# Causal attention on two pairs of score banks and one shared bank, and local attention that mixes fp32 probabilities: one change to a three-stage transformer kernel

## The chip, the cores and the metric

The kernel runs on one core of one Trainium2 chip, as one program. TensorE (PE) does matmuls and transposes, VectorE (DVE) and ScalarE (ACT) empty its PSUM banks and do the elementwise work, GpSimd (POOL) does side work, SyncE (SP) issues most DMAs. PSUM has eight banks of 128 partitions x 512 fp32 numbers. The metric is the device time of one execution, in microseconds (us).

## The reference

Input x is 8 x 1024 x 256 in fp32. Three stages follow each other:

```python
# 1: causal attention, 16 heads of 16, q and k layer-normed per head
q = _layernorm((x @ Wq.T).reshape(N, L, H, D).transpose(0, 2, 1, 3), gq, bq)   # k alike, v plain
attn = softmax(where(causal, einsum('nhld,nhmd->nhlm', q, k), NEG))
x = _layernorm(x + (attn @ v).reshape(N, L, EMB) @ Wo.T + bo)
# 2: two layers of local attention, 8 heads of 64, window 128
q, k, v = split(shift_token(x) @ wqkv, 3)
q, k = rotary_xpos(l2norm(q) * qs, l2norm(k) * ksc)
x = x + local_attention(q, k, v) @ wo     # each row sees its own and the block of 128 before
#    each followed by a gated MLP
a, g = split(layernorm(shift_token(x)) @ w1 + b1, 2)
x = x + (a * gelu(g)) @ w2 + b2
# 3: a last residual and layer norm
```

## The kernel before

**Causal stage** (`causal_attention`, lines 33 to 795). For each of 8 batches there are 4 groups of 4 heads, and each group is a loop of 24 iterations `v` (r = v // 2 a piece of work, p = v % 2 a pair of heads). An iteration on PE is: `scores` (queries by keys, into the two banks `S`, only to find each row's maximum), `scores_t` (the same product turned, with the maximum of the group before already folded in, into the two banks `ST`), on even v `values` (fp32 probabilities times values into bank `O`), and then one of the inserted uses: turns of q, k and of the maxima (`turn_pair`, at the v of `TURN_AT`), turns of the output (`turn_out`), the projections of the group after the next (`PROJ_AT`), and for some groups the turn and output projection of the batch before (`FT_AT`, `FO_AT`) or the turn of the next x (`XT_AT`). DVE reduces each `S` to maxima (`maximum`, L666), ACT exponentiates each `ST` into `a_pT` (`expo`, L546). Before each `scores` PE waits for the maximum of the iteration before (`max_ok`, n*PR + v + 1), since there is one pair `S`. The inserted uses have three banks: `XP` for projections and finishing, `XA` for turned stacks that ACT takes, `XD` for those that DVE takes. A turned stack is a pair: one half into `XD`, one into `XA`, in the same iteration. The order of everything is written out by hand.

**Local stage** (`local_layers`, L797 on). Two layers, each a loop over 64 tiles of 128 rows. For each tile and each half of the heads (hf, four heads): `scores` into the four-head tile `S`; `maximum` on DVE (L1591, L1594); `expo` on ACT (L1398), which also sums each row with an accumulator; `turn_p` on PE (L1243), eight transposes of `l_prob` into two banks `T`; ACT copies `T` rounded to fp32r (`p_hi`, L1406) and DVE writes the rest (`p_lo`, L1599); `mix` (L1259) multiplies both with the values, which are also split into a high and a low part (L1423 on ACT, L1585 on DVE): for each head and each of its two key blocks one matmul of `pT_hi` by 128 columns (both parts of v) and one of `pT_lo` by 64. ACT copies the low half of the output out (`out_lo`, L1411), DVE adds the high half (L1608) and multiplies by the reciprocal of the row's sum (`normalise`, L1606 to L1612). Between these stand the projections, norms, rotations and stacks of the next tile: on DVE the rotation of q (L1564 to L1569) follows the q projection (L1204), and then come the residual, the norms of k, `p_lo` of the first half, the maximum of the second. The MLP and the last norm are not touched.

What fp32r is: 4-byte operands that PE takes at its reduced precision in one matmul, where plain fp32 operands take more than one pass.

## Time and profile before

| | us |
|---|---|
| time, median of 3 runs | 5509.97 (5504.06 to 5513.26) |
| the profiled execution | 5514.73 |
| its span, first to last instruction | 5513.1 |
| causal stage, main loop (76 to 1846) | 1770 |
| its tail and the load of the local stage's weights (1846 to 1987) | 141 |
| local attention, layer 0 (1987 to 3243) and 1 (3712 to 4957) | 1256 and 1245 |
| MLPs, weights between the layers, last norm | the rest |

The page gives the span's busy shares, a picture in 40 slices, the chain that ended last, and groups of instructions. The views used below are the windows (busy time and granted clock of a stretch), the waits (who waited for whom), the table of groups by form, and timelines (instructions in order; in brackets the idle time before one and what ended it). Ends of matmuls are modelled, so distances between starts are surer than durations. The clock is given as a share of 2.4 GHz; in single microseconds it is 1.00 or 0.50 (1.2 GHz) apart from the ones in which it changes.

### The profile page before, as it was taken

Reading aid. Unit: us, or ns where it says so; the run is one execution under the profiler, and the core shown is the slowest. Engines: PE = TensorE matmul, PEld = TensorE weight load, DVE = VectorE, ACT = ScalarE, POOL = GpSimd, SP = SyncE. Lnnn points to the kernel's source line nnn. Section 1 sums busy time; section 2 is a strip of 40 time slices with the busy share of each in tenths; the row PEclk is TensorE's granted clock in tenths of the full one; section 3 lists DMA queues with packets and bytes.
Section 4 is the critical chain, followed back from the end, with each engine's and each line's share of the span. In section 5 each row is a group of like instructions: output and inputs, shape, how many; then the busy total and the mean of one; then the engine's idle time right before and its main releaser. Section 6 shows DMA issues by size and latency. Waiting matters only on the chain.

```text
span 5513.1 us, 102444 instructions
## 1 busy us (share of the span) xinstructions
PE 4783.2 (87%) x35500; PEld 3765.1 (68%) x35500; DVE 3751.1 (68%) x7027; ACT 3000.5 (54%) x6311; POOL 2285.6 (41%) x1480
## 2 busy tenths in 40 slices
PE   5888888888888769999999989969999999998992
PEld 4555555555555358888888878858888888887882
DVE  4666656666666368888888855557888888884557
ACT  3555555555555346676666643326666766663330
POOL 5334344434343134444444434434444444443442
PEclk8998999999989779999999989989999999999996
DMA  1000000000000010000000011120000000001116
GB/s 59 24 2 24 24 2 24 6 20 24 2 25 16 8 58 18 18 17 17 17 17 17 17 35 50 48 69 17 17 17 17 17 19 17 17 15 45 53 48 211
DMA packets 153124, 160.42 MB, mean 29 GB/s; under 512 B 10268, under 2 KB 143415, under 8 KB 152759
## 3 DMA queue, kind: packets, MB, share of 16 engines
q1 hardware_dynamic: 147990, 139.45, 8.0%
q10 hardware_dynamic: 4896, 17.83, 1.0%
q8 instruction: 146, 2.39, 0.2%
q14 instruction: 92, 0.75, 0.0%
HBM read 102.42 MB, written 54.82 MB: 29 GB/s over the span
## 4 chain that ended last, share of the span: by engine, by line
PE 41%; DVE 11%; issue 7%; ACT 4%; DMA 1%; DVEq 1%; POOL 0%; ACTq 0%; SPq 0%; POOLq 0%
PE l_F L1204 12%; PE l_F L1333 5%; PE l_T L1333 5%; PE l_O L1259 4%; PE l_T L1243 3%; DVE l_mx L1591 3%; DVE l_qd L1569 3%; PE l_S L1344 2%; PE l_F L1222 2%; PE l_S L1233 2%; ACT l_prob L1398 2%; DVE l_pT_lo L1599 2%; ACT l_pT_hi L1406 1%; PE l_F L1344 1%; PE l_O L1344 1%
## 5 line engine op out<-in xcount | busy, mean ns | idle before, releaser
L666 DVE TENSOR_REDUCE a_pm<-a_S 128x2 f32<-128x1024 f32 (+3 forms) x768 | 735.5, 958 | 473.1 <-PE a_S L337 326.6
L546 ACT ACTIVATE a_pT<-a_ST 128x1024 f32<-128x1024 f32 (+3 forms) x792 | 642.7, 811 | 639.1 <-PE a_ST L337 419.1
L1398 ACT ACTIVATE l_prob<-l_S,l_mx,l_rn 128x256 f32<-128x256 f32 x1024 | 567.0, 567 | 187.9 <-DVE l_mx L1594 187.9
L1122 POOL TENSOR_TENSOR l_ta<-l_kc,l_tab 128x512 f32<-128x512 f32 x130 | 168.1, 1293 | 1108.4 <-ACT l_kc L1379 1108.4
L348 PE MATMUL a_S<-a_kT,a_qT 48*128 48x512 f32 (+3 forms) x1536 | 354.3, 457 | 216.6 <-DVE a_pm L666 194.0
L348 PEld LDWEIGHTS a_S<-a_kT,a_qT 48*128 48x128 f32 x1536 | 152.7, 194 | 514.4 <-DVE a_pm L666 366.6
L1259 PE MATMUL l_O<-l_v,l_pT_hi 128*128 128x128 f32 x2048 | 476.7, 294 | 21.4 <-DVE l_pT_lo L1599 15.6
L1243 PE MATMUL l_T<-l_ident,l_prob 128*128 128x128 f32 x2048 | 331.1, 300 | 171.7 <-ACT l_prob L1398 171.7
L1599 DVE TENSOR_TENSOR l_pT_lo<-l_T,l_pT_hi 128x512 fp32r<-128x512 f32 x512 | 342.1, 689 | 173.9 <-ACT l_pT_hi L1406 168.1
L227 POOL TENSOR_TENSOR a_qk_sq<-a_qk 128x1024 f32<-128x1024 f32 x34 | 64.4, 1895 | 951.6 <-ACT a_vals L526 951.6
L1158 POOL TENSOR_TENSOR m_hid_lo<-m_hid,m_hid_hi 128x512 fp32r<-128x512 f32 x192 | 250.0, 1302 | 498.2 <-ACT m_hid_hi L1480 498.0
L1243 PEld LDWEIGHTS l_T<-l_ident,l_prob 128*128 128x128 f32 x2048 | 263.0, 154 | 220.2 <-ACT l_prob L1398 189.7
L241 POOL TENSOR_TENSOR a_st<-a_st,a_half 128x64 f32<-128x64 f32 x33 | 348.5, 10561 | 114.4 <-DVE a_st L649 113.2
L373 PE MATMUL a_O<-a_pT,a_vals 128*32 128x512 f32 (+3 forms) x3176 | 387.4, 563 | 0.5 <-ACT a_pT L546 0.5
L1233 PE MATMUL l_S<-l_k_hi,l_q_st 128*128 128x256 f32 x1024 | 373.1, 365 | 0.0
L1406 ACT ACTIVATE l_pT_hi<-l_T 128x512 fp32r<-128x512 f32 x512 | 291.1, 594 | 144.1 <-PE l_T L1243 144.1
L1204 PE MATMUL l_F<-l_wq_hi,l_hT_hi 128*128 128x512 f32 x780 | 365.1, 468 | 5.0 <-DVE l_hT_lo L1534 4.7
L1259 PE MATMUL l_O<-l_v,l_pT_lo 128*128 128x64 f32 x2048 | 366.3, 261 | 0.0
L1259 PEld LDWEIGHTS l_O<-l_v,l_pT_hi 128*128 128x128 f32 x2048 | 330.4, 191 | 49.5 <-issue 47.9
L361 PE MATMUL a_ST<-a_qmT,a_kT 64*128 64x512 f32 (+3 forms) x1584 | 344.6, 430 | 12.7 <-ACT a_pT L546 12.2
L1204 PE MATMUL l_F<-l_wq_lo,l_hT_hi 128*128 128x512 f32 x780 | 345.8, 443 | 0.0
L1204 PE MATMUL l_F<-l_wq_hi,l_hT_lo 128*128 128x512 f32 x780 | 344.0, 441 | 0.0
(267 smaller groups left out, 14471.6 us busy)
## 6 DMA issues: line engine op xcount, KB each, us to landing
m_x<-states SPq DMA_DIRECT2D x34, 512.0 KB, 4.0
l_xt<-states SPq DMA_DIRECT2D x130, 128.0 KB, 2.1
states<-l_yb SPq DMA_DIRECT2D x130, 128.0 KB, 1.7
states<-m_y SPq DMA_DIRECT2D x32, 512.0 KB, 2.9
a_xr<-x SPq DMA_DIRECT2D x9, 1024.0 KB, 5.6
a_xb<-x SPq DMA_DIRECT2D x9, 1024.0 KB, 7.6
states<-a_xr SPq DMA_DIRECT2D x9, 1024.0 KB, 4.4
f_y<-states ACTq DMA_DIRECT2D x18, 512.0 KB, 4.7
```

What stands on the lines that cost most here:

```text
L241: pool.tensor_tensor(st[:, 2, :], st[:, 1, :], half[:, :], ALU.pow).then_inc(rstd_ok, 1)
L348: mm = pe.matmul(S[:, h, 0:k1 - k0], qT[a:a + SR, p, i * P:(i + 1) * P], kT[slot][a:a + SR, p, k0:k1], start=True, stop=not diagonal)
L373: mm = pe.matmul(O[VW * j:VW * (j + 1), q0:BANK], vals[:, g, kt, j, :], pT[:, r % NP, j, q0:BANK], start=(kt == 0), stop=(kt == (c + 1) * ...
L546: act.activation(pT[:, r % NP, 2 * p:2 * p + 2, q0:BANK], ST[:, :, q0:BANK], ACT.Exp).then_inc(exp_ok, 1)
L666: dve.tensor_reduce(pm[:, 2 * p:2 * p + 2, at:at + 1], S[:, :, 0:k1 - k0], AX.X, ALU.max, negate=True).then_inc(max_ok, 1)
L1204: mm = pe.matmul(FP[s][:, :], a[:, k, :], w[:, k, s * W:(s + 1) * W], start=(z == 0), stop=(z == len(ops) - 1))
L1233: pe.matmul(S[:, h, :], q_st[:, hh, :], kk[:, hh].rearrange("p a n -> p (a n)"), start=(z == 0), stop=False)
L1243: tr = pe.transpose(T[:, c, z * P:(z + 1) * P], prob[:, hf * HH + h, s, :], ident[:, :])
L1259: mm = pe.matmul(O[:, 2 * h * D:(2 * h + n) * D], a[:, hf, h, s, :], vs[:, s, hh, 0:n, :].rearrange("p a d -> p (a d)"), start=(z == 0), s ...
L1333: mm = pe.matmul(dst[0:r, :], w[:, c, off + k * P:off + k * P + r], a[:, c, :], start=(z == 0), stop=(z == len(ops) - 1))
L1398: e = act.activation(prob[:, hh].rearrange("p a n -> p (a n)"), S[:, hh % HH, :], ACT.Exp, bias=mx[:, 1, hh:hh + 1], scale=rn[:, v, hh:hh ...
L1599: dve.tensor_tensor(pT_lo[:, hf, 2 * c:2 * c + 2].rearrange("p h s n -> p (h s n)"), T[:, c, :], pT_hi[:, hf, 2 * c:2 * c + 2].rearrange(" ...
```

## The change

In the causal stage the eight banks are shared out anew. `S` becomes two pairs, used in turn by even and odd v, so `scores` of v waits for the maximum of v - 2 (`max_ok` starts at 2). `XP`, `XA` and `XD` become one bank `X`. All inserted uses stand in a table `PLAN`, one for each v at most; each waits for the release of the use before it (`before`, `released`). A turned stack is now two uses: the half for ACT ("a") at v, the half for DVE ("d") at v + 1. Projections stand at v = 13 to 16, the sums of squares on DVE at 20 and 22 rather than 22 and 23. In the last, score-free pass two of the four output blocks are finished within the loop.

In the local stage probabilities and values stay fp32. `turn_p` is as before; ACT copies the first bank of `T` and DVE the second, once each, into `l_pT`. The values are copied once and get a column of ones, so a matmul gives 64 output columns and the row's sum; `mix` is two fp32 matmuls of 65 columns for a head. The accumulator of the exponential, `p_hi`/`p_lo`, `values_lo`, `out_lo` and the add of the halves are gone; `normalise` reads sum and output from PSUM.

```diff
-        XP, XA, XD = ps("a_XP", [P, BANK]), ps("a_XA", [P, BANK]), ps("a_XD", [P, BANK])
-        S = ps("a_S", [P, 2, BANK])
+        X = ps("a_X", [P, BANK])
+        S = [ps(f"a_S{i}", [P, 2, BANK]) for i in range(2)]
...
-        TURN_AT = {1: "q1", 3: "k1", 5: "m1", 11: "m0", 20: "q0", 22: "k0"}
-        OUT1_AT, OUT0_AT = 7, 12
+        BASE = {0: "q1a", 1: "q1d", 2: "k1a", 3: "k1d", 4: "m1a", 5: "m1d", 6: "o1", 10: "m0a", 11: "m0d", 12: "o0",
+                13: "p0", 14: "p1", 15: "p2", 16: "p3", 18: "q0a", 19: "q0d", 20: "k0a", 21: "k0d"}
+        PLAN = [{**BASE, 17: "t0", 22: "f0", 23: "t1"}, {**BASE, 7: "f1", 8: "t2", 9: "f2", 17: "t3", 22: "f3"},
+                {**BASE, 7: "x0", 8: "x1", 9: "x2", 12: "x3", 17: "o0"}, BASE]
...
-        PROJ_AT = (13, 15, 17, 19)
-        XT_AT = (5, 7, 9, 11)
-        FT_AT = (0, 3, 8, 11)
-        FO_AT = (2, 5, 10, 13)
...
+        def before(v, g, n, b):
+
+            earlier = [u for u in sorted(PLAN[g]) if u < v]
+            if earlier:
+                return released(PLAN[g][earlier[-1]], n, b)
+            return released(PLAN[g - 1][max(PLAN[g - 1])], n - 1, b if g else b - 1)
...
-            dve.nop().then_inc(max_ok, 1)
+            dve.nop().then_inc(max_ok, 2)
...
-        vs = keep("l_v", [P, 2, H, 2, D], F32R)
+        vs = keep("l_v", [P, 2, H, D + 1], F32)
...
                     for h in range(HH):
                         if h % 2 == 0:
-                            pe.wait_ge(pT_lo_ok, 4 * t + 2 * hf + h // 2 + 1)
+                            pe.wait_ge((pT_act, pT_dve)[h // 2], 2 * t + hf + 1)
                         hh = hf * HH + h
 
-                        ops = ((pT_hi, 2, 0), (pT_lo, 1, 0), (pT_lo, 1, 1), (pT_hi, 2, 1))
-                        for z, (a, n, s) in enumerate(ops):
-                            mm = pe.matmul(O[:, 2 * h * D:(2 * h + n) * D], a[:, hf, h, s, :],
-                                           vs[:, s, hh, 0:n, :].rearrange("p a d -> p (a d)"),
-                                           start=(z == 0), stop=(z == len(ops) - 1))
+                        for s in range(2):
+                            mm = pe.matmul(O[:, h * (D + 1):(h + 1) * (D + 1)], pT[:, hf, h, s, :], vs[:, s, hh, :],
+                                           start=(s == 0), stop=(s == 1))
...
                         e = act.activation(prob[:, hh].rearrange("p a n -> p (a n)"), S[:, hh % HH, :], ACT.Exp,
-                                           bias=mx[:, 1, hh:hh + 1], scale=rn[:, v, hh:hh + 1],
-                                           accum_out=mx[:, 2, hh:hh + 1])
+                                           bias=mx[:, 1, hh:hh + 1], scale=rn[:, v, hh:hh + 1])
...
-                def p_lo(t, hf):
-                    for c in range(2):
-                        dve.wait_ge(pT_hi_ok, 4 * t + 2 * hf + c + 1)
-                        dve.tensor_tensor(pT_lo[:, hf, 2 * c:2 * c + 2].rearrange("p h s n -> p (h s n)"), T[:, c, :],
-                                          pT_hi[:, hf, 2 * c:2 * c + 2].rearrange("p h s n -> p (h s n)").bitcast(F32),
-                                          ALU.subtract).then_inc(pT_lo_ok, 1)
+                def p_taken(t, hf):
+                    dve.wait_ge(pT_done, 4 * t + 2 * hf + 2)
+                    dve.tensor_copy(pT[:, hf, 2:4].rearrange("p h s n -> p (h s n)"), T[:, 1, :]).then_inc(pT_dve, 1)
```

Where it moves instructions, first in the causal stage on PE, iterations v = 1 and the scores of v = 2. Before:

```order
L348 MATMUL a_S<-a_kT,a_qT 128x128 [waits a_max_ok]
L348 MATMUL a_S<-a_kT,a_qT 128x128
L337 MATMUL a_S<-a_mask_b,a_ident_b 128x128 x4
L357 REGISTER_ALU
L361 MATMUL a_ST<-a_qmT,a_kT 128x512 [waits a_exp_ok]
L361 MATMUL a_ST<-a_qmT,a_kT 128x512
L337 MATMUL a_ST<-a_mask_b,a_ident_b 128x128 x4
L317 MATMUL a_XD<-a_ident,a_part_q 128x128 [waits a_xd_ok]
L317 MATMUL a_XD<-a_ident,a_part_q 128x128 x3
L317 MATMUL a_XA<-a_ident,a_part_q 128x128 [waits a_xa_ok]
L317 MATMUL a_XA<-a_ident,a_part_q 128x128 x3
L348 MATMUL a_S<-a_kT,a_qT 128x256 [waits a_max_ok]
```

After, from the inserted use of v = 0 to the scores of v = 2:

```order
L332 MATMUL a_X<-a_ident,a_part_q 128x128 [waits a_xd_ok]
L332 MATMUL a_X<-a_ident,a_part_q 128x128 x3
L352 MATMUL a_S<-a_kT,a_qT 128x128 [waits a_max_ok]
L352 MATMUL a_S<-a_kT,a_qT 128x128
L340 MATMUL a_S<-a_mask_b,a_ident_b 128x128 x4
L361 REGISTER_ALU
L365 MATMUL a_ST<-a_qmT,a_kT 128x512 [waits a_exp_ok]
L365 MATMUL a_ST<-a_qmT,a_kT 128x512
L340 MATMUL a_ST<-a_mask_b,a_ident_b 128x128 x4
L440 REGISTER_ALU
L332 MATMUL a_X<-a_ident,a_part_q 128x128 [waits a_xa_ok]
L332 MATMUL a_X<-a_ident,a_part_q 128x128 x3
```

The first half of the stack moved up by one iteration, and the second half, once behind DVE's release of another bank, now waits for ACT's copy of the first (`a_xa_ok`).

Second, the local stage on DVE, from the residual of a tile to the scaled maximum of its second half. Before:

```order
L1548 TENSOR_TENSOR l_yb<-l_O,l_xt 128x256 [waits l_d_y0]
L1554 TENSOR_REDUCE l_ss<-l_sq 128x8 [waits l_k_sq_ok]
L1556 TENSOR_SCALAR l_ss<-l_ss 128x8 [waits l_k_sum_ok]
L1598 ISA
L1599 TENSOR_TENSOR l_pT_lo<-l_T,l_pT_hi 128x512 [waits l_pT_hi_ok]
L1598 REGISTER_ALU
L1599 TENSOR_TENSOR l_pT_lo<-l_T,l_pT_hi 128x512 [waits l_pT_hi_ok]
L1590 REGISTER_ALU
L1591 TENSOR_REDUCE l_mx<-l_S 128x4 [waits l_s_done]
L1594 TENSOR_TENSOR l_mx<-l_mx,l_rn 128x4 [waits l_m_ok,l_q_rn_ok]
```

After:

```order
L1530 TENSOR_TENSOR l_yb<-l_O,l_xt 128x256 [waits l_d_y0]
L1536 TENSOR_REDUCE l_ss<-l_sq 128x8 [waits l_k_sq_ok]
L1538 TENSOR_SCALAR l_ss<-l_ss 128x8 [waits l_k_sum_ok]
L1574 ISA
L1575 COPY l_pT<-l_T 128x512 [waits l_pT_done]
L1567 REGISTER_ALU
L1568 TENSOR_REDUCE l_mx<-l_S 128x4 [waits l_s_done]
L1571 TENSOR_TENSOR l_mx<-l_mx,l_rn 128x4 [waits l_m_ok,l_q_rn_ok]
```

One copy that waits for PE stands where two subtractions stood that waited for ACT. Third, the mix of the first half on PE, after:

```order
L1252 MATMUL l_O<-l_v,l_pT 128x65 [waits l_pT_act]
L1252 MATMUL l_O<-l_v,l_pT 128x65 x3
L1252 MATMUL l_O<-l_v,l_pT 128x65 [waits l_pT_dve]
L1252 MATMUL l_O<-l_v,l_pT 128x65 x3
L1234 REGISTER_ALU
L1237 MATMUL l_T<-l_ident,l_prob 128x128 [waits l_exp_ok]
```

Eight matmuls stand where sixteen stood, in the same place between the stacks and the next transposes of probabilities.

## Rows read from the trace of the kernel before

**Rows 1.** Page, part 1: busy us, share of the span, instructions of each engine.

```profile
PE 4783.2 (87%) x35500; PEld 3765.1 (68%) x35500; DVE 3751.1 (68%) x7027; ACT 3000.5 (54%) x6311; POOL 2285.6 (41%) x1480
```

**Rows 2.** Windows, stages and two short stretches: busy us (x instructions) per engine, TensorE clock, DMA, GB/s.

```profile
76.00:1846.00 1770.00, 1544.70 (x14188) 935.65 (x14188) 1098.22 (x1637) 926.96 (x1405) 723.87 (x256) 0.91 0.05 15
1050.00:1060.00 10.00, 9.21 (x83) 5.83 (x81) 5.01 (x8) 4.71 (x8) 0.00 (x0) 1.00 0.00 1
1846.00:1987.00 141.00, 67.53 (x364) 39.45 (x362) 46.72 (x84) 32.88 (x47) 16.16 (x15) 0.58 0.17 54
1987.00:3243.00 1256.00, 1139.47 (x7937) 1020.32 (x7935) 1017.57 (x1943) 851.98 (x2176) 555.63 (x450) 0.94 0.06 18
3712.00:4957.00 1245.00, 1141.51 (x7937) 1021.61 (x7936) 1015.08 (x1924) 854.32 (x2180) 559.30 (x455) 0.94 0.06 17
4531.00:4533.00 2.00, 2.00 (x7) 1.62 (x6) 1.51 (x6) 1.63 (x5) 1.64 (x1) 0.50 0.00 0
```

**Rows 3.** PE's waits in 76:1846; the narrowest score matmuls in the table by form.

```profile
PE a_S L348 <- DVE a_pm L666: 194.0, 217, 2.1
...
L348 PE MATMUL a_S<-a_kT,a_qT 48*128 48x128 f32 x256 | 51.5, 399 | 111.1 <-DVE a_pm L666 90.9 <-issue 19.5 <-ACT a_kT L538 0.8
```

**Rows 4.** PE's longest wait in 1987:3243, layer 0 of the local stage.

```profile
PE l_T L1243 <- ACT l_prob L1398: 85.9, 64, 1.3
```

**Rows 5.** Timeline of PE, local tiles: start us, duration us, instruction, idle before.

```profile
4512.14 0.66 PE L1243 MATMUL l_T<-l_ident,l_prob 128*128 128x128 f32 x4 [1.34 <-ACT l_prob L1398]
...
4518.83 0.60 PE L1268 MATMUL l_T<-l_ident,l_osb 128*128 128x128 f32 x4
...
4523.48 1.03 PE L1243 MATMUL l_T<-l_ident,l_prob 128*128 128x128 f32 x8
...
4526.99 0.30 PE L1259 MATMUL l_O<-l_v,l_pT_hi 128*128 128x128 f32 x1
...
4530.31 0.95 PE L1243 MATMUL l_T<-l_ident,l_prob 128*128 128x128 f32 x4 [1.34 <-ACT l_prob L1398]
```

**Rows 6.** Timeline of DVE, the tile from 4518.83 on.

```profile
4522.51 0.69 DVE L1564 TENSOR_TENSOR l_ta<-l_F,l_tab 128x512 f32<-128x512 f32 x1 [0.87 <-PE l_F L1204]
...
4526.15 1.29 DVE L1599 TENSOR_TENSOR l_pT_lo<-l_T,l_pT_hi 128x512 fp32r<-128x512 f32 x2
4527.36 1.22 DVE L1591 TENSOR_REDUCE l_mx<-l_S 128x4 f32<-128x1024 f32 x1
```

**Rows 7.** Timeline of ACT: the same tile, after the maximum.

```profile
4529.05 0.56 ACT L1398 ACTIVATE l_prob<-l_S,l_mx,l_rn 128x256 f32<-128x256 f32 x1 [1.47 <-DVE l_mx L1594]
...
4529.61 0.55 ACT L1398 ACTIVATE l_prob<-l_S,l_mx,l_rn 128x256 f32<-128x256 f32 x1
```

**Rows 8.** Weight loads by tile and in the timeline; eight fp32 records of the causal stage.

```profile
L373 PEld LDWEIGHTS a_O<-a_pT,a_vals x3176: 106/109/156, 74.3 to 1891.3; 128*32 128x32 f32 x199
...
4527.29 0.30 PEld L1259 LDWEIGHTS l_O<-l_v,l_pT_hi 128*128 128x128 f32 x2
...
4527.73 0.30 PEld L1259 LDWEIGHTS l_O<-l_v,l_pT_hi 128*128 128x128 f32 x2
...
1002.37 1.06 PE L373 MATMUL a_O<-a_pT,a_vals 128*32 128x512 f32 x8
1003.36 0.44 PE L348 MATMUL a_S<-a_kT,a_qT 48*128 48x384 f32 x2
```

**Rows 9.** Timelines of PE and ACT in the causal stage: scores, turned scores, one copy.

```profile
1008.22 0.50 PE L348 MATMUL a_S<-a_kT,a_qT 48*128 48x512 f32 x2
...
1010.04 0.49 PE L348 MATMUL a_S<-a_kT,a_qT 48*128 48x512 f32 x2 [1.08 <-DVE a_pm L666]
...
1859.26 0.50 PE L361 MATMUL a_ST<-a_qmT,a_kT 64*128 64x512 f32 x2 [0.82 <-ACT a_pT L546]
1860.88 0.51 PE L361 MATMUL a_ST<-a_qmT,a_kT 64*128 64x512 f32 x2 [1.12 <-ACT a_pT L546]
...
1008.32 0.60 ACT L538 ACTIVATE a_qT<-a_XA 128x512 fp32r<-128x512 f32 x1 [1.20 <-PE a_XA L317]
```

More of the change, by code:

```diff
@@ L418, in _ @@
             pe.wait_ge(part_lo, 2)
-            turn_half(part[0], 0, 1, XD).then_inc(xd_done, 1)
-            turn_half(part[0], 0, 0, XA).then_inc(xa_done, 1)
-            pe.wait_ge(xd_ok, 1)
-            turn_half(part_k, 0, 1, XD).then_inc(xd_done, 1)
-            pe.wait_ge(xa_ok, 1)
-            turn_half(part_k, 0, 0, XA).then_inc(xa_done, 1)
+            for z in range(4):
+                turn_half((part[0], part_k)[z // 2], 0, z % 2, Z[z])
             with pe.Fori(0, B) as b:
@@ L453, in _ @@
-                        if v == OUT1_AT:
-                            turn_out(n, 1)
-                        if v == OUT0_AT:
-                            turn_out(n, 0)
-                        if v in TURN_AT:
-                            what = TURN_AT[v]
-                            if what == "m1":
+                        if v not in PLAN[g]:
+                            continue
+                        use = PLAN[g][v]
+                        kind, i = use[0], int(use[1])
+                        pe.wait_ge(*before(v, g, n, b))
@@ L500, in _ @@
-            values(n, R - 1, GROUPS - 1)
-            pe.wait_ge(qkv_ok, (n + 2) * PAIRS)
-            for k in range(2):
-                pe.wait_ge(o_ok, 2 * n + 2)
-                finish_turn(B, k)
-                finish_out(B, k)
-            pe.wait_ge(ot_ok, 2 * n + 3)
-            for ii in range(CH):
-                t = pe.transpose(XD[:, ii * P:(ii + 1) * P], ot[:, 1, ii * P:(ii + 1) * P], ident[:, :])
-            t.then_inc(on_done, 1)
+                    turn_half(part[1], 1, 0, X)
@@ new lines, in _ @@
+                if v == 2:
+                    pe.wait_ge(xa_ok, n * USES + FIRST + 1)
+                    turn_half(part[1], 1, 1, X)
+                if v == 4:
+                    pe.wait_ge(xd_ok, n * USES + FIRST + 1)
+                    turn_out(n, 1)
+                if v == 12:
+                    pe.wait_ge(o_ok, 2 * n + 1)
+                    turn_out(n, 0)
+                if v in (14, 18):
+                    k = (14, 18).index(v)
+                    pe.wait_ge(o_ok, 2 * n + 2)
+                    if k:
+                        pe.wait_ge(res_ok, B * PAIRS + k)
+                    finish_turn(k)
@@ L599, in _ @@
                     out_taken(n, 1)
-                if v == TAIL_M1:
-                    take(n * USES + FIRST, qmT, 1)
+                if v == 1:
+                    take(n * USES + FIRST, qmT, 1, X[:, :])
                 if v == 2 * first_of[1]:
                     out_taken(n, 0)
+                if v in (14, 18):
+                    finish_hi(B, (14, 18).index(v))
             out_taken(n + 1, 1)
-            for k in range(PAIRS):
+            for k in range(2, PAIRS):
                 finish_hi(B, k)
@@ L710, in residual @@
                 rows = xr[:, 2 * k:2 * k + 2, :].rearrange("p i e -> p (i e)")
-                dve.tensor_tensor(rows, XP[:, :], rows, ALU.add).then_inc(res_ok, 1)
+                dve.tensor_tensor(rows, X[:, :], rows, ALU.add).then_inc(res_ok, 1)
             def statistics(b, i):
@@ L769, in _ @@
[L769 to L772 removed]
+                            if v < PR - 2:
+                                statistics(b, v - (PR - TILES))
+                        if kind == "x":
+                            x_lo(b + 1, int(use[1]), X)
+                        if kind in "qkm" and use[2] == "d":
+                            take(n * USES + FIRST + USE[use[0:2]],
+                                 {"q": qT, "k": kT[(g + (use == "k0d")) % 2], "m": qmT}[kind], int(use[1]), X[:, :])
```

278 lines of the change are left out of this document (118 added, 160 removed).

## The prediction

> **What bounds the kernel now.** I read the page's busy shares first, then windows by stage, then PE's waits in each stage, then timelines. PE is busy for 87% of the span, DVE for 68%, ACT for 54% [rows 1], so a change has to shorten PE's work or its waits. The windows split the span: the causal loop takes 1770.0 us with PE busy for 1544.7 at a mean clock of 0.91; the two local layers take 1256 and 1245 us with PE idle for 117 and 103 at 0.94 [rows 2]. The change touches these three, 4271 us, and the causal tail of 141. So two things are lost beside PE's work: its waits, and time at the lower clock level. The second hangs on the first: in a local tile PE stood still until 4530.31 and then ran at 0.50, 1.2 GHz, from 4531 to 4533, while the stretch 1050 to 1060, with 0.8 us of idle time, kept 1.00 [rows 2, 5].
>
> In the causal loop 194.0 of the 225.3 idle us end with a maximum on DVE [rows 3]; half of all (111.1) stand before the narrowest pieces, which come at a group's start and at v = 10 behind wide ones. In a local layer PE's waits are almost one wait: 85.9 us in 64 waits of 1.34 for the exponential of the second half, before its transposes [rows 4, 5].
>
> **Part 1, the local tile.** From one such transpose at 4512.14 to the next at 4530.31 a tile takes 18.17 us at full clock [rows 5]. The mix starts at 4526.99, where it waited 0.16, and lasts 1.8 (below), so without waits the transposes would start at 4528.63, and PE's bare work is 18.17 - 1.68 = 16.5 us (rounded). The mean tile takes (1256 + 1245) / 128 = 19.54 [rows 2], so 1.37 us are lost to the lower clock and small waits.
>
> Mix on PE: sixteen fp32r matmuls become eight fp32 ones. The causal `values` are fp32 with PE, and each of their matmuls stands as two records, each with a load: 3176 of them for 1588 matmuls. A load of 32 columns takes 109 ns; eight records over 512 columns start at 1002.37 and are through at 1003.36, four column groups at a time, so a record streams at about two cycles a column [rows 8]. For 65 columns that is 130 cycles or 54 ns. The mix of before is paced by its 128-column loads instead: four of them in 4527.73 - 4527.29 = 0.44 us, 0.11 each, however few columns follow [rows 8]. Sixteen records of 0.11 us are 1.8 us, what stands there now. Bounds: 54 ns a record if loads were free (-0.9 us a half), and 0.11 + 0.054 = 0.164 if they hide behind nothing (+0.86). I take 0.11, since the fp32r rows, whose load has the same size, show it.
>
> DVE, from the q projection at 4522.51 to the first half's subtractions at 4526.15 nothing changes. The two subtractions take 4527.36 - 4526.15 = 1.21 to the maximum [rows 6], one copy half of that, so the maximum starts at 4526.75, 0.61 sooner. It and the scaling take 1.69 to the exponential at 4529.05 [rows 6, 7], now 4528.45. On ACT two exponentials with accumulator reads take 1.26 to PE's start at 4530.31 [rows 5, 7]. Without the reads the second starts 0.10 before the first's 0.56 is over, as ACT's other instructions do here: 0.46 + 0.56 + 0.05 = 1.07 (bounds: 0.85 if a 256-column exponential were as short as a plain copy, 1.26 if the reads were free). PE gets its data at 4529.52 and is there at 4528.63: a wait of 0.9 remains where 1.68 stood, and the one before the mix goes, as DVE's copy now needs PE alone. The late thing next is the same chain, from q's projection over DVE. The value split, the output's low half and the add are hidden already (PE waits for none of them); they cost and give nothing. The tile comes to 16.5 + 0.9 = 17.4. A wait of 0.9 alone should not bring the lower clock; I leave 0.05 for it. Gain 19.54 - 17.45 = 2.09 us a tile, x 128 = **268 us**. Bounds: 1.25 a tile if the clock stays as it is (160 us), 2.3 (294) with the short exponential.
>
> A rule speaks against this part. The Trainium skill, "FP8 and Floating Point Precision", section TensorE Precision Notes, says that true fp32 is "4 passes through PE array". Two records at two cycles a column are four passes of columns, so the trace agrees on streaming, but it shows two loads and not four. With four loads a matmul a half would take 3.6 us; that is a rival below.
>
> **Part 2, the causal loop.** A group takes 1770 / 32 = 55.3 us. Idle time is 225.3, and each of 217 waits costs PE some 0.17 more between starts than the idle column says (an estimate: in the tile above 1.34 idle are 1.5 from start to start), together 8.2 us a group; the clock costs 0.09 x 55.3 = 5.0; bare work is 42.1.
> What goes: scores need the maximum of the iteration before no longer. With one pair two wide scores start 1010.04 - 1008.22 = 1.82 us apart [rows 9]. What is late next: the turned scores still have one pair of banks, so they start no closer than a wide exponential allows, 1860.88 - 1859.26 = 1.62 in the tail, where there are no scores [rows 9]. A wide pair gains 0.2, not 1.8. Full gain is had where the exponentials are narrow or the maximum comes behind norms: v = 0 and 10, the 111.1 us of [rows 3].
> What comes: one bank for 22 to 25 uses a group. A hand-over costs PE's last transpose to ACT's start (some 0.2, an estimate), the copy of 0.60 [rows 9] and 0.05, 0.85 us. Half "d" at odd v comes 0.7 us (scores and turned scores) after half "a", so it waits 0.15 to 0.65 us at v = 1, 3, 5, 19, 21; projections at 15 and 13 wait 0.3 to 0.4 for ACT's copy and for DVE's normalising. Queued behind each such wait on PE are the next scores, for which DVE waits, but DVE now has a pair in stock.
> Laid out by hand over the 24 iterations of group 3, waits come to: hand-overs 2.1 us, exponential loop (v = 9, 10, 12, 18, with ACT also making the stacks' high parts at v = 10 and 11) 3.1, maxima 1.3: some 6.0 with what groups 1 and 2 add by their finishing turns. That is 2.2 fewer than 8.2. They are spread, most under 1 us, so I take the clock's share from 5.0 to 1.7 (between 0 and 5). A group: 42.1 + 6.0 + 1.7 = 49.8, gain 5.5 x 32 = **176 us**. Bounds: 0 if waits only change their names, 9.3 x 32 = 298 if waits fall to 4 and the clock to 0.
>
> **Part 3, tail.** Two of four output blocks are finished inside the score-free pass, whose turned scores wait 0.82 to 1.12 us for exponentials anyway [rows 9]. Each takes about 6 us now; some are given back as longer iterations: 7 us in all, an estimate between 0 and 12. POOL, SP, the DMAs and the MLPs keep their work and cover.
>
> **Sum.** 268 + 176 + 7 = 451 us. The profiled execution took 5514.7 (span 5513.1), so 5063.6; the median of the runs lies 4.8 lower, and the forecast for it is 5509.97 - 451 = **5059 us**.
>
> **Rivals.**
> - *Loads unhidden.* Each fp32 record costs 0.164. The first half's extra 0.86 falls into the 0.9 wait, the second's counts: +0.86 x 128 = 110 us, 5169. For it: no row shows a 128-column fp32 load. Against: two passes of 32-column loads hide well.
> - *The bank trades waits for waits.* The causal loop gains nothing, as hand-overs and exponentials eat the 2.2 us and the clock stays: 5059 + 176 = 5235. For it: the 1.62 against 1.82. Against: 111.1 us stand where neither binds.
> - *Four loads a matmul, hidden.* A half is 8 x 4 x 0.11 = 3.6, +1.8; 0.9 of the first is covered: 2.7 x 128 = 345, 5404. Against: two records.
> - *Slower.* Four loads that hide behind nothing: a matmul costs 4 x (0.11 + 0.027) = 0.55 us, a half 4.4, +2.6; (1.7 + 2.6) x 128 = 550, 5609. It decides from about 0.5 us a matmul; now 0.22 is spent on the same head and block pair.
> - *All waits go.* Local tiles at 16.6 (376 us), groups at 46 (298), tail 7: 4829. For it: the stretch with little idle time kept its clock at 1.00 [rows 2]. Against: the chain over DVE that leaves 0.9 in each tile.
>
> **How the numbers follow.** Forecast (4990 to 5150) 0.57, loads unhidden 0.10, trade 0.14, four hidden loads 0.08, all waits go 0.06, slower 0.05. The range reaches down over part of the last but one and up over the trade: 4960 to 5270, leaving about 0.19 out. About 0.2% is what a measurement here can tell from no change. Faster by more: 0.94, all cases but the slower one, less 0.01 for what lies between; within: 0.01; slower: 0.05.
>
> **What the changed profile should show.** Local: no wait before the mix, waits before the second half's transposes of about 0.7 in the idle column, x 64 a layer; records of `l_O` 4096 a pair of layers with loads 0.11 apart; clock 0.99 or more; layers near 1117 us. Causal: a loop near 1594, waits for `a_pm` under 50 us, new ones for `a_pT` and for the copies out of `a_X`, clock about 0.97. I am wrong if loads stand over 0.13 apart, if the wait for `l_prob` stays over 1 us, or if the waits for `a_pT` and `a_X` together come near 190 us.

## The result, and the profile after

The changed kernel takes 5295.7 us (median of 4 runs, 5291.19 to 5300.03) where the kernel before takes 5509.36 (5504.06 to 5513.26): a ratio of 0.9613, 95% interval 0.9596 to 0.9629. That is 214 us less, where 451 were forecast; the time lies above the range.

The page of the changed kernel, part 1, answers to [rows 1]; the windows below it (columns as in [rows 2]) are the causal loop, its tail, and the two local layers.

```profile
PE 4664.2 (88%) x35500; PEld 3680.8 (69%) x35500; DVE 3496.9 (66%) x6385; ACT 2724.7 (51%) x4775; POOL 2283.5 (43%) x1482
```

```profile
76.00:1726.00 1650.00, 1516.95 (x14184) 893.95 (x14182) 1066.39 (x1641) 921.32 (x1407) 726.12 (x257) 0.97 0.05 16
1726.00:1854.00 128.00, 56.67 (x358) 34.59 (x355) 44.14 (x80) 32.15 (x46) 13.64 (x16) 0.65 0.18 59
1854.00:3065.00 1211.00, 1098.43 (x7930) 1001.48 (x7928) 904.66 (x1613) 716.81 (x1407) 552.86 (x449) 0.95 0.06 19
3530.00:4743.00 1213.00, 1106.39 (x7941) 1006.73 (x7942) 908.33 (x1610) 721.13 (x1416) 558.74 (x455) 0.95 0.06 17
```

Against [rows 2] the causal loop gained 1770 - 1650 = 120 us (forecast 176), the tail 13 (7), the local layers 45 + 32 = 77 (268). The window of layer 0 before is drawn wider than that of layer 1; from its first maximum to its last each layer gained 37 (1223.5 to 1186.3, and 1223.1 to 1185.8). So most of what is missing is missing in the local stage, and its clock hardly rose, 0.94 to 0.95.

PE's longest wait in layer 0 answers to [rows 4], where it was 85.9 us:

```profile
PE l_T L1237 <- ACT l_prob L1390: 98.8, 64, 1.6
```

DVE lost some 110 us of work a layer (1017.57 to 904.66 busy in the windows above), and PE's wait for the exponential behind it grew. One tile at full clock shows how. First PE, then DVE, ACT and POOL (columns as in [rows 5]):

```profile
4300.10 0.60 PE L1260 MATMUL l_T<-l_ident,l_osb 128*128 128x128 f32 x4
...
4307.98 1.90 PE L1252 MATMUL l_O<-l_v,l_pT 128*128 128x65 f32 x16
4311.41 0.65 PE L1237 MATMUL l_T<-l_ident,l_prob 128*128 128x128 f32 x4 [1.53 <-ACT l_prob L1390]
```

```profile
4301.63 0.16 DVE L1571 TENSOR_TENSOR l_mx<-l_mx,l_rn 128x4 f32<-128x4 f32 x1
...
4307.35 0.68 DVE L1575 COPY l_pT<-l_T 128x512 f32<-128x512 f32 x1
4307.95 1.21 DVE L1568 TENSOR_REDUCE l_mx<-l_S 128x4 f32<-128x1024 f32 x1
4309.26 1.03 DVE L1571 TENSOR_TENSOR l_mx<-l_mx,l_rn 128x4 f32<-128x4 f32 x1
```

```profile
4310.34 1.93 ACT L1390 ACTIVATE l_prob<-l_S,l_mx,l_rn 128x256 f32<-128x256 f32 x4 [1.50 <-DVE l_mx L1571]
```

```profile
4307.52 1.65 POOL L1123 TENSOR_TENSOR l_rn<-l_ss,l_half 128x8 f32<-128x8 f32 x1
4309.24 1.04 POOL L1126 TENSOR_TENSOR l_qd<-l_ta,l_rn 128x512 f32<-128x512 f32 x1
```

The mix is as forecast: sixteen records in under 1.9 us, no wait before it. The maximum starts 0.60 us after the copy, as forecast, and 7.85 us after the turn of the output (4307.95 - 4300.10) where it started 8.53 after it before (4527.36 - 4518.83 [rows 5, 6]): 0.68 sooner, where 0.61 was forecast. But the scaling of the maximum, four numbers a partition, takes 1.03 us here and 0.16 in the first half of the same tile (4301.63). It ends at 4310.29, and POOL's multiply of k, which began 0.02 us before it, ends at 4310.28. The exponential starts 10.24 us after the turn of the output (4310.34 - 4300.10); before it was 4529.05 - 4518.83 = 10.22 [rows 5, 7]. The whole of the 0.68 us was eaten. In the trace of the kernel before, POOL and DVE at the same place (the second DVE line; the first is the same scaling in the tile's first half):

```profile
4527.95 1.04 POOL L1132 TENSOR_TENSOR l_qd<-l_ta,l_rn 128x512 f32<-128x512 f32 x1
```

```profile
4520.88 0.16 DVE L1594 TENSOR_TENSOR l_mx<-l_mx,l_rn 128x4 f32<-128x4 f32 x1
...
4528.68 0.34 DVE L1594 TENSOR_TENSOR l_mx<-l_mx,l_rn 128x4 f32<-128x4 f32 x1
```

There the multiply ended at 4528.99 and the scaling at 4529.02. The trace before already held the two together; it cost only 0.18 us, since DVE arrived late. It is so in every tile: the second half's scaling overlaps the multiply in all 128 of both traces, and takes 0.33 to 0.34 us before and 1.03 to 1.04 after.

PE's waits in the causal loop (76:1726) answer to [rows 3]:

```profile
PE a_ST L365 <- ACT a_pT L536: 53.6, 95, 0.9
PE a_S L352 <- issue: 22.9, 7, 3.7
PE a_X L400 <- DVE a_oT_lo L695: 10.4, 8, 1.3
PE a_X L332 <- DVE a_xT_lo L633: 9.3, 8, 1.2
PE a_X L316 <- DVE a_xT_lo L633: 9.1, 16, 0.8
```

The 194.0 us for `a_pm` are gone. The exponential loop stands for 53.6, the hand-overs of the one bank for some 50 in several rows.

### The profile page after: what moved, and what is told of

Same layout as the page of the kernel before. It is cut to its first block, busy times and chain, and to the rows that moved or that the text cites. A ratio compares the mean times of both kernels' runs of the same rounds, so it can differ in the third digit from the quotient of the medians.

```text
span 5297.0 us, 99651 instructions
## 1 busy us (share of the span) xinstructions
PE 4664.2 (88%) x35500; PEld 3680.8 (69%) x35500; DVE 3496.9 (66%) x6385; ACT 2724.7 (51%) x4775; POOL 2283.5 (43%) x1482
## 4 chain that ended last, share of the span: by engine, by line
PE 43%; DVE 11%; issue 8%; ACT 2%; DMA 1%; POOL 1%; DVEq 1%; SPq 0%; POOLq 0%
PE l_F L1198 12%; PE l_F L1325 5%; PE l_T L1325 5%; PE l_O L1252 4%; PE l_T L1237 3%; DVE l_mx L1568 3%; DVE l_mx L1571 3%; PE l_S L1336 2%; PE l_F L1216 2%; PE l_S L1227 2%; ACT l_prob L1390 1%; DVE l_ss L1536 1%; PE l_F L1336 1%; PE l_O L1336 1%; PE l_S L1229 1%
## 5 line engine op out<-in xcount | busy, mean ns | idle before, releaser
L1390 ACT ACTIVATE l_prob<-l_S,l_mx,l_rn 128x256 f32<-128x256 f32 x1024 | 493.8, 566 | 194.1 <-DVE l_mx L1571 194.1
L1252 PE MATMUL l_O<-l_v,l_pT 128*128 128x65 f32 x4096 | 485.8, 272 | 0.0
L1252 PEld LDWEIGHTS l_O<-l_v,l_pT 128*128 128x128 f32 x4096 | 477.5, 192 | 0.0
L352 PE MATMUL a_S<-a_kT,a_qT 48*128 48x512 f32 (+3 forms) x1536 | 342.2, 442 | 24.7 <-issue 22.9
L1568 DVE TENSOR_REDUCE l_mx<-l_S 128x4 f32<-128x1024 f32 x256 | 311.4, 1216 | 69.0 <-PE l_S L1229 67.9
L377 PE MATMUL a_O<-a_pT,a_vals 128*32 128x512 f32 (+3 forms) x3176 | 355.2, 520 | 0.5 <-ACT a_pT L536 0.5
L1198 PE MATMUL l_F<-l_wq_hi,l_hT_hi 128*128 128x512 f32 x780 | 353.1, 453 | 1.9 <-DVE l_hT_lo L1516 1.9
L1130 POOL TENSOR_TENSOR l_rn<-l_ss,l_half 128x8 f32<-128x8 f32 x130 | 212.7, 1636 | 301.6 <-DVE l_ss L1538 301.6
L1216 PE MATMUL l_F<-l_ident,l_qd 128*128 128x128 f32 x2080 | 289.0, 285 | 10.4 <-ACT l_qd L1376 10.4
L1575 DVE COPY l_pT<-l_T 128x512 f32<-128x512 f32 x256 | 175.3, 685 | 176.2 <-PE l_T L1237 176.2
```

The costliest lines, as they stand in the source:

```text
L377: mm = pe.matmul(O[VW * j:VW * (j + 1), q0:BANK], vals[:, g, kt, j, :], pT[:, r % NP, j, q0:BANK], start=(kt == 0), stop=(kt == (c + 1) * ...
L1198: mm = pe.matmul(FP[s][:, :], a[:, k, :], w[:, k, s * W:(s + 1) * W], start=(z == 0), stop=(z == len(ops) - 1))
L1216: tr = pe.transpose(FZ[z][:, h * P:(h + 1) * P], qd[:, s, hf * HH + h, :, :].rearrange("p a d -> p (a d)"), ident[:, :])
L1252: mm = pe.matmul(O[:, h * (D + 1):(h + 1) * (D + 1)], pT[:, hf, h, s, :], vs[:, s, hh, :], start=(s == 0), stop=(s == 1))
L1390: e = act.activation(prob[:, hh].rearrange("p a n -> p (a n)"), S[:, hh % HH, :], ACT.Exp, bias=mx[:, 1, hh:hh + 1], scale=rn[:, v, hh:hh ...
L1568: dve.tensor_reduce(mx[:, 0, hs], S[:, :, :], AX.X, ALU.max, negate=True).then_inc(m_ok, 1)
```

## Experiments

**The two parts alone.** `local_only` has the causal stage of before, `causal_only` the local stage of before.

> The new local stage with the causal stage of the kernel before. If the two parts are worth what the windows of the two traces say (local layers 1256 + 1245 = 2501 us before, 1211 + 1213 = 2424 after), this kernel takes 77 us less than the kernel before: about 5432. If the parts act on each other (the causal stage's end or the clock after it changes what the local stage gets), it lies more than 15 us from that.

> The new causal stage with the local stage of the kernel before. By the windows (loop 1770 to 1650, tail 141 to 128) it takes 133 us less than the kernel before: about 5376. Together with the other part alone the gains should add to the whole, 214 us; a sum off by more than 15 us would mean that the parts act on each other.

Measured: 5424.16 us (ratio 0.9854, 0.9837 to 0.987) and 5372.2 (0.9753, 0.9737 to 0.977), against 5503.77 for the kernel before in the same series: 79.6 and 131.6, together 211 where both parts in one kernel gave 214. The parts add; each can be studied by itself.

**POOL held back.** The changed kernel, where `front` on POOL gets an argument more, `scaled`:

```diff
                     pool.wait_ge(k_rot, f + 1)
+                    if scaled is not None:
+                        pool.wait_ge(mx_ok, scaled)
                     pool.tensor_tensor(qd[:, 1, :, 0, :], ta[:, 1],
...
-                            front(U * m + l + u + 1, next_tile(q, u), (u + 1) % 2)
+                            front(U * m + l + u + 1, next_tile(q, u), (u + 1) % 2, 2 * (U * m + u) + 2)
```

> The changed kernel, with one wait more on POOL in the local stage: its multiply of the rotated k by the reciprocal norms (1.04 us) starts only once DVE has scaled the second half's maximum. Theory A, DVE's small scaling (128 x 4, two operands in SBUF) is held while POOL's multiply runs: the scaling takes 0.16 to 0.2 us as it does in the first half, not 1.03; the exponential starts 0.8 us sooner, PE's wait before the second half's transposes falls from 1.53 to about 0.7, POOL ends about 0.2 us later than before. 0.8 x 128 = 102 us at least, and with fewer drops of the clock 110 to 190: 5105 to 5190. Theory B, the scaling is late for another reason (it starts when its reciprocal norms or the maximum are visible, and its duration is a wait): the scaling still takes about 1 us, no change within 10 us, or a loss since POOL is later.

Measured: 5086.54 us (0.9238, 0.9222 to 0.9253), 209 less than the changed kernel, from a wait that was *added*. All 256 scalings of the run (duration ns min/median/max), then the changed kernel's for comparison, where it was split between the halves:

```profile
L1573 DVE TENSOR_TENSOR l_mx<-l_mx,l_rn x256: 161/163/165, 1853.3 to 4530.6; 128x4 f32<-128x4 f32 x128
```

```profile
L1571 DVE TENSOR_TENSOR l_mx<-l_mx,l_rn x256: 161/597/1039, 1853.8 to 4739.4; 128x4 f32<-128x4 f32 x128
```

In a tile of pool_hold DVE and POOL, then layer 0's wait, and the layers' windows:

```profile
4206.03 0.16 DVE L1573 TENSOR_TENSOR l_mx<-l_mx,l_rn 128x4 f32<-128x4 f32 x1
```

```profile
4206.27 1.04 POOL L1128 TENSOR_TENSOR l_qd<-l_ta,l_rn 128x512 f32<-128x512 f32 x1 [0.34 <-DVE l_mx L1573]
```

```profile
PE l_T L1239 <- ACT l_prob L1392: 43.1, 64, 0.7
```

```profile
1854.00:2959.00 1105.00, 1048.59 (x7928) 961.32 (x7926) 848.21 (x1612) 717.23 (x1407) 552.76 (x449) 1.00 0.07 20
3425.00:4532.00 1107.00, 1056.91 (x7935) 967.10 (x7936) 850.18 (x1605) 720.57 (x1413) 558.63 (x454) 0.99 0.06 19
```

Theory A holds, theory B falls. POOL started 0.34 us late, and what waited for its result (ACT, 1.0 us in 2 waits) had waited as long without the edit (1.1 in 2). The gain a tile is (1211 + 1213 - 1105 - 1107) / 128 = 1.66 us: 0.87 of wait (98.8 - 43.1 over 64), and 0.8 that came with the clock, which with waits of 0.67 stays at 1.00 and 0.99 (PE's busy time in layer 0 falls from 1098.43 to 1048.59 us for the same instructions). It lies above the 110 to 190 that I gave, by the clock.

**The same scaling in another form.** POOL as in the changed kernel:

```diff
-                    dve.tensor_tensor(mx[:, 1, hs], mx[:, 0, hs], rn[:, v, hs], ALU.mult).then_inc(mx_ok, 1)
+                    for hh in range(hf * HH, (hf + 1) * HH):
+                        o = dve.tensor_scalar(mx[:, 1, hh:hh + 1], mx[:, 0, hh:hh + 1], rn[:, v, hh:hh + 1], None, ALU.mult)
+                    o.then_inc(mx_ok, 1)
```

> The changed kernel, in which DVE scales the maxima with four instructions of one column each, whose second operand is a scalar per partition and not a second tensor; POOL does what it did. Theory A, narrow form (what is held is an instruction with two tensor operands in SBUF): the four take 0.1 to 0.2 us each in both halves and run beside POOL's multiply; the wait before the second half's transposes falls from 1.53 to about 1.0, the time by 0.4 x 128 = 50 to 100 us, though the first half's scaling becomes 0.2 longer. Theory A, wide form (any small DVE instruction that reads SBUF is held behind POOL's multiply): the first of the four takes about 1 us, the time rises by 10 to 30 us. Theory B (the reciprocal norms come late): the first of the four is as late as the one instruction was.

Measured: 5194.29 us (0.9433, 0.9418 to 0.9449), 101 less than the changed kernel, at the upper end of what the narrow form gave. All 1024 instructions of the new form, then one set of four and POOL's multiply beside it:

```profile
L1572 DVE TENSOR_SCALAR l_mx<-l_mx,l_rn x1024: 201/204/218, 1853.4 to 4639.9; 128x1 f32<-128x1 f32 x171
```

```profile
4209.71 0.58 DVE L1572 TENSOR_SCALAR l_mx<-l_mx,l_rn 128x1 f32<-128x1 f32 x4
```

```profile
4209.68 1.04 POOL L1126 TENSOR_TENSOR l_qd<-l_ta,l_rn 128x512 f32<-128x512 f32 x1
```

They run inside POOL's multiply and are never held (maximum 218 ns), though they read the same two tiles. So not every DVE instruction waits for POOL: the form with two tensors in SBUF does, this one with a scalar for each partition does not. Other forms were not tried. The wait of layer 0 fell to 71.4 us in 64.

The Trainium skill, "SBUF — State Buffer", section Who interferes with whom, says that "A DVE instruction with two SBUF inputs contends with a GpSimd instruction that reads SBUF", and section SBUF: two separate sides, that of the two whichever starts first keeps the shared ports for its whole instruction. For the multiply the trace agrees, 1.03 us against 0.16; for POOL's power, which reads SBUF too, it does not (next experiment).

**Less work ahead of the maximum, no wait.** ACT takes both banks of the first half's turned probabilities; the `p_taken(t, 0)` that goes is DVE's.

```diff
                     act.activation(pT[:, hf, 0:2].rearrange("p h s n -> p (h s n)"), T[:, 0, :],
                                    ACT.Copy).then_inc(pT_act, 1)
+                    if hf == 0:
+                        act.wait_ge(pT_done, 4 * t + 2)
+                        act.activation(pT[:, 0, 2:4].rearrange("p h s n -> p (h s n)"), T[:, 1, :],
+                                       ACT.Copy).then_inc(pT_dve, 1)
...
-                            p_taken(t, 0)
                             maximum(t, f, 1, u % 2)
```

> The changed kernel, in which ACT takes both banks of the first half's turned probabilities, with no wait added on POOL. The second half's maximum then starts 0.60 us sooner, and its scaling is due at about 0.05 to 0.5 us before POOL's multiply starts. Theory A (a small DVE operation with two tensor operands in SBUF is held only while POOL's multiply runs, and not by POOL's power before it): the scaling slips in ahead and takes 0.16 us, the exponential starts 1.4 us sooner though only 0.60 us of work left DVE; as in the kernel with both edits, a tile takes 16.6 us, the kernel 5000 to 5025. If 0.60 us less work gave 0.60 us sooner and no more (the reading of a chain without a hold), the tile would fall from 18.8 to about 18.2 or, with fewer drops of the clock, 17.6: 5140 to 5220. If POOL's order of instructions moves so that its multiply comes first in some tiles, the time lies between.

> The kernel of pool_hold, in which ACT takes both banks of the first half's turned probabilities, so that DVE's maximum of the second half starts without a copy (0.60 us) ahead of it. If DVE's chain is what leaves 0.67 us of wait in each tile there (41.1 us in 61 waits a layer), the wait falls to 0.1 or less and the time by 0.5 x 128 = 64 us or a little more, from 5086 to 5010 to 5035. If POOL's power (1.65 us, to 0.05 us before the maximum ended) holds DVE's scaling as its multiply did, or if the mix has to wait for ACT's second copy, half of it is lost: 5040 to 5070.

Measured: act_copies 5009.7 us (0.9098, 0.9079 to 0.9116); with the wait on POOL besides, hold_act_copies 5012.18 (0.9091, 0.9076 to 0.9106). The two are the same, and each lies where it was expected if only the multiply holds the scaling. Taking 0.60 us from DVE gave 286 us, 2.2 a tile. DVE and POOL in a tile of act_copies, and its layer 0:

```profile
4109.77 1.21 DVE L1572 TENSOR_REDUCE l_mx<-l_S 128x4 f32<-128x1024 f32 x1
4111.09 0.16 DVE L1575 TENSOR_TENSOR l_mx<-l_mx,l_rn 128x4 f32<-128x4 f32 x1
```

```profile
4109.93 1.65 POOL L1123 TENSOR_TENSOR l_rn<-l_ss,l_half 128x8 f32<-128x8 f32 x1
4111.66 1.04 POOL L1126 TENSOR_TENSOR l_qd<-l_ta,l_rn 128x512 f32<-128x512 f32 x1
```

```profile
1852.00:2923.00 1071.00, 1053.78 (x7951) 965.65 (x7950) 812.43 (x1551) 742.53 (x1474) 552.16 (x448) 0.99 0.07 21
```

The scaling gets in 0.57 us ahead of the multiply. It ran beside POOL's power (1.65 us on 8 columns) at its usual 0.16 us, so that instruction did not hold it; the second half's scaling lies within the power in all 128 tiles, and none took longer than 165 ns. PE has no wait left in the layer (none between 1860 and 2890), and a tile takes 1071 / 64 = 16.7, close to the 16.5 of bare work that the prediction read from [rows 5].

**The hold in the kernel before.** The same wait on POOL there:

> The kernel before with the same wait added on POOL (multiply of k only once the second half's maximum is scaled). Theory A (DVE's scaling is held while POOL's multiply runs): in the trace of before POOL's multiply ended at 4528.99, and the scaling, 0.34 us long in place of 0.16, at 4529.02, so the two chains ended together and holding POOL back can give 0.18 us a tile at most, 23 us, less what POOL's later multiply costs (it would end some 1 us later): between 25 us less and 20 us more than the kernel before. If it gave 100 us or more here too, the hold would be something that the kernel before paid in full, and my reading of why its trace hid it would be wrong.

Measured: 5468.81 us (0.9926, 0.991 to 0.9943), 41 less, outside what I gave. Layer 0's wait, which was 85.9 us:

```profile
PE l_T L1245 <- ACT l_prob L1400: 74.7, 64, 1.2
```

The wait fell by what was expected, 0.18 each or 22 for both layers. The other 19 I had not counted; they are the clock's. From first to last maximum a layer takes 1203.4 us for 1223.5. PE's idle time is 11 less, and its busy time falls from 1126.7 to 1117.3 for the same instructions, at a mean clock of 0.95 for 0.94.

The three kernels in which only the hold was lifted agree on this. By the same windows of layer 0, a wait shorter by 11.0 us gave 20.1 here, 26.9 gave 49.8 in scale_columns and 54.8 gave 102.7 in pool_hold, each 1.8 to 1.9 times the wait. The added wait on POOL is worth 41 us before and 209 after the change, five times as much, because DVE was held for 0.18 us there and for 0.87 here.

**The second pair of score banks.** One pair again, and then the pair given to the turned scores:

```diff
-                dst = S[v % 2]
-                pe.wait_ge(max_ok, n * PR + v + 1)
+                dst = S[0]
+                pe.wait_ge(max_ok, n * PR + v + 2)
```

and for st_double in addition, with `ST` as two tiles of two banks:

```diff
-                pe.wait_ge(exp_ok, n * PR + v + 2)
+                pe.wait_ge(exp_ok, n * PR + v + 1)
...
-                    mm = pe.matmul(ST[:, h, q0:BANK], kT[slot][a:a + STACK, p, kt * P:(kt + 1) * P],
+                    mm = pe.matmul(ST[v % 2][:, h, q0:BANK], kT[slot][a:a + STACK, p, kt * P:(kt + 1) * P],
```

> The changed kernel with one pair of score banks again: scores of v wait for the maximum of v - 1, as in the kernel before, but one bank X and the new plan stay. Theory C (the second pair is what gives the causal gain): waits for a_pm of 180 us or more come back, and the one bank's hand-overs stay; the causal loop takes 1760 to 1820 us, the kernel 5400 to 5470. Rival D (the plan, which spreads the inserted uses one to an iteration, gives the gain): the loop stays under 1690, the kernel under 5335.

> The changed kernel with the second pair of banks given to the turned scores instead of the scores: scores wait for the maximum of v - 1, turned scores for the exponential of v - 2. The kernel with one pair of each took 5440.7 (causal loop and tail 138 us longer than changed), with a_pm waits of 122 us and a_pT waits of 20. Theory C (maxima bind first, and the pair belongs to the scores): only the a_pT waits go, 20 to 50 us less than that kernel: 5390 to 5420. Rival G (a pair on either side lets the two chains slide past each other, so it is worth as much on the exponentials' side): 5290 to 5340.

Measured: s_single 5440.72 us (0.9874, 0.9855 to 0.9893), st_double 5454.26 (0.9905, 0.9887 to 0.9924). PE's waits in s_single from 76 to 1700 and in st_double from 76 to 1850, which is not all of either loop:

```profile
PE a_S L352 <- DVE a_pm L659: 122.2, 194, 1.9
...
PE a_ST L365 <- ACT a_pT L536: 19.8, 29, 0.8
```

```profile
PE a_S L352 <- DVE a_pm L659: 129.9, 203, 1.9
...
PE a_O L377 <- ACT a_pT L536: 12.1, 25, 0.5
```

The loops end at 1862 and 1908. Over the whole of them the waits for `a_pm` are 135.4 us in 215 and 137.2 in 214, those for exponentials 22.5 in 33 and 12.1 in 25; the 122 and 20 in the expectation for st_double are of the shorter window. Without the second pair all of the causal gain and a little more is lost (145 us; the loop takes 1786, inside C's range): the plan with one bank gives nothing by itself. On the other side the pair is worth nothing either, not even the 20 to 50 I gave it: turned scores no longer wait, but `values` then waits for exponentials. D and G fall. C had s_single's time right, though 135 us of `a_pm` waits came back and not 180, and its 5390 to 5420 for st_double was too low.

**How much the exponentials hold.** Half of the causal stage's exponentials are left out.

```diff
-                act.activation(pT[:, r % NP, 2 * p:2 * p + 2, q0:BANK], ST[:, :, q0:BANK], ACT.Exp).then_inc(exp_ok, 1)
+                act.activation(pT[:, r % NP, 2 * p:2 * p + 2, q0:(q0 + BANK) // 2], ST[:, :, q0:(q0 + BANK) // 2], ACT.Exp).then_inc(exp_ok, 1)
```

> The changed kernel, in which ACT exponentiates only the first half of the columns of each turned score in the causal stage (the other half of the probabilities is left out); PE, DVE and the local stage do what they did. Theory E (the one pair of banks for turned scores, held through a wide exponential, is what limits the causal loop now): the waits for a_pT (53.6 us in 95 waits) go, and with some 0.17 a wait more between starts and part of the clock's loss the loop falls from 1650 by 60 to 110 us: 5185 to 5235. Rival F (another chain is as late: maxima on DVE, or the hand-overs of the one bank): new waits take their place, the loop falls by less than 30 us: above 5265.

Measured: 5222.21 us (0.948, 0.9464 to 0.9496), 73 less than the changed kernel, inside E; the loop takes 1584 us, 66 less. In it (76:1660) the waits for `a_pT` fell from 53.6 us to 14.0 in 41, and 13.4 for `a_pm` came: a part of F's case too. The maxima are the next late thing, close behind.

**The jump back of the causal loop.** Each batch PE waits once for issue, at the first scores (in the changed kernel):

```profile
897.63 0.48 PE L352 MATMUL a_S<-a_kT,a_qT 48*128 48x128 f32 x2 [3.41 <-issue]
```

```diff
-            with pe.Fori(0, B) as b:
-                for g in range(GROUPS):
+            with pe.Fori(0, B // 2) as bb:
+                for b, g in [(2 * bb + u, g) for u in range(2) for g in range(GROUPS)]:
```

and the same on ACT and DVE; with 4 for 2 in four_batches.

> The kernel of hold_act_copies (5012.2), in which the causal loop's body on PE, ACT and DVE holds two batches, so that it jumps back 4 times and not 8. In the changed kernel PE waits 3.0 to 3.7 us for issue at each jump, and the group behind the jump takes 52 to 54 us at a clock of 0.91 to 0.94, where the one group that kept 1.00 took 48.4. Theory H (the jump costs its wait, and the wait brings the lower clock): each jump saved gives 3.3 + 4 = 7.3 us, four of them 29: 4975 to 4990. Rival I (the lower clock comes there from other waits, of the group before): each gives its wait alone, 13 us: 4995 to 5002. If the longer body has to be fetched at more cost, the time does not fall.

> The kernel of act_copies with four batches in the body of the causal loop on PE, ACT and DVE: it jumps back twice. Against 8 jumps, 4 of them fewer gave 5012.2 - 4989.5 = 22.7 us, 5.7 each. If a jump costs the same wherever it is saved, 6 fewer give 34 us from 5009.7: 4976, between 4970 and 4985. If a longer body brings waits of its own for instructions, it is no faster than the kernel with two batches, 4989.

Measured: 4989.49 us (0.9071, 0.9055 to 0.9086) and 4973.84 (4968.4 to 4974.06; 0.9029, 0.9014 to 0.9044). By the medians four jumps fewer gave 22.7 us and six gave 35.9, 5.7 and 6.0 each. These medians are of different series, though; by the ratios to the kernel before, four jumps gave only 11 us (0.9091 to 0.9071, with intervals that meet), which doesn't tell H from I. The loops in the traces do. From their first scores to their last they take 1654.8 us in hold_act_copies, 1650.8 in act_copies, 1626.6 in two_batches and 1612.5 in four_batches: 24 to 28 us for four jumps, 38 for six, so 6.0 to 7.0 each. That is near H (7.3) and far from I (3.3). Group 0 behind a jump (changed kernel), and the first group 0 without one (two_batches):

```profile
1106.60:1159.12 52.52, 49.31 (x454) 28.91 (x447) 32.12 (x48) 29.94 (x46) 18.03 (x8) 0.94 0.01 2
```

```profile
279.80:328.94 49.14, 45.57 (x442) 27.04 (x443) 32.03 (x48) 29.04 (x46) 19.96 (x8) 1.00 0.00 1
```

Within two_batches the four groups 0 inside a body ran at 1.00, 0.97, 1.00 and 1.00, the three behind a jump at 0.93, 0.91 and 0.87. The very first, with no jump ahead, ran at 0.92 there and at 1.00 in the changed kernel, so a jump is not the only thing that lowers the clock at that place.

The Trainium skill, "Runtime: NRT & Kernel Launch", section Instruction fetch mechanics, says that a taken branch to a place outside what is already loaded forces a fetch before execution goes on. The wait for issue at the jump agrees; that it is a fetch no row here shows.

four_batches is the fastest version: 322 us less than the changed kernel, 532 less than the kernel before of its series (5506.14).

## Why the prediction was wrong, step by step

**Mix on PE: right.** 0.11 us a record was taken; sixteen records stand in under 1.9 us, so the loads hide. The rivals with unhidden or four loads fall.

**DVE to the maximum: right.** The copy took 0.60, the maximum came 0.68 us sooner for 0.61.

**"It and the scaling take 1.69 to the exponential": the step that failed.** It took the distance from the maximum's start to the exponential in [rows 6, 7] as DVE's own work and moved it as a block. 1.32 are the maximum, 0.16 the scaling and some 0.03 the hand-over; the rest was the scaling waiting for an instruction on another engine, and that one stayed where it was. Moved up by 0.68, the scaling met it in full: 1.03. The exponential was forecast 0.60 us sooner (4528.45 for 4529.05) and came 0.02 later. The chain that set the exponential had been two chains that ended together, one over DVE and one over POOL (from ACT's copy of k through the rotation and the power to the multiply), and the prediction saw the one with waits in its rows. A held instruction shows no idle time: it shows as a longer duration.

**Exponentials: right.** Two of them take 1.07 (4311.41 - 4310.34).

**"A wait of 0.9 alone should not bring the lower clock": right, but not tried here.** The waits stayed at 1.53, and so did the drops. In pool_hold, with 0.67, the layers ran at 1.00 and 0.99. There the layers take 2212 us, 17.28 a tile, where 17.45 was forecast: without the hold part 1 is worth 289 us against the 268 of the sum. So of the 191 us missing in part 1, the one step is the whole: its 0.87 us of wait a tile, and the clock that went with the wait.

**Causal loop: mechanism right, bare work mis-sized.** Forecast were 42.1 + 6.0 + 1.7 = 49.8 a group; it is 1650 / 32 = 51.56. By the same measures the idle time is 133 / 32 = 4.2, with 0.17 for each of some 180 waits 5.1, and the clock 0.03 x 51.6 = 1.5. Both were forecast a little high. Two slips in the sum of the waits lie within this: the waits laid out come to 2.1 + 3.1 + 1.3 = 6.5 and not 6.0, and of the 111.1 us "where neither binds" 19.5 were waits for issue at the jump back [rows 3], which the second pair could not remove (22.9 after). What is left is 44.9 of bare work and not 42.1. Part of it is how I priced the clock. Group 2 of a batch at either clock, same instructions, changed kernel:

```profile
1006.04:1054.60 48.56, 44.35 (x427) 25.79 (x426) 34.32 (x49) 28.25 (x45) 26.46 (x11) 1.00 0.21 66
1213.30:1266.87 53.57, 49.97 (x427) 28.68 (x426) 34.30 (x49) 28.30 (x45) 26.46 (x11) 0.87 0.18 60
```

0.13 of clock cost 5.0 us and not 0.13 x 53.57 = 7.0. Of these 2.0, 0.6 are waits that shrink while PE is slow (idle 3.60 for 4.21); why PE's busy time rose by 5.6 only is not shown. At 0.72 of its face the clock's 5.0 before become 3.6, and the bare work 43.5; after, 1.1 and 45.3. By this estimate the remaining 1.8 a group is work that the change adds and that I put at nothing. A turned stack was one pair, from 1007.19 (kernel before) to the scores at 1008.22 [rows 9], 1.03 us:

```profile
1007.19 0.66 PE L317 MATMUL a_XD<-a_ident,a_part_q 128*128 128x128 f32 x4
```

Now each half stands alone, 0.58 us from 906.17 to the next scores at 906.75, and again from 907.56 to 908.14:

```profile
906.17 0.65 PE L332 MATMUL a_X<-a_ident,a_part_k 128*128 128x128 f32 x4
906.75 0.38 PE L352 MATMUL a_S<-a_kT,a_qT 48*128 48x256 f32 x2
...
907.56 0.66 PE L332 MATMUL a_X<-a_ident,a_part_k 128*128 128x128 f32 x4
908.14 0.44 PE L352 MATMUL a_S<-a_kT,a_qT 48*128 48x384 f32 x2
```

Six stacks a group: 6 x (1.16 - 1.03) = 0.8. The other 1.0 a group (32 us) I can't place; it stays open.

**What the profile was to show.** The mark "if the wait for `l_prob` stays over 1 us" is what came true. The waits for `a_pm` are gone as said, those for `a_pT` and `a_X` together come to some 103, short of the 190 of the trade.

**The rivals.** The measured time lies near that of the bank's trade (5235), but for another reason: s_single shows that the second pair is worth 145 us. None of the rivals was the one that happened: an engine off PE's path, whose instruction holds another's.
